# Recurrence: the two waits at one instruction listed in the other order (h on VectorE, turn of v on TensorE)

**Profiler page.** One profiled execution on the slowest core, in us unless ns is written; L12 is line 12 of the kernel. 1 busy time (PEld: TensorE's weight loads), 2 busy tenths in 40 slices (PEclk: granted clock), 3 DMA queues, 4 the chain that ended last, 5 costly groups with the idle time before them and its releaser, 6 DMA issues.

```text
span 1399.4 us, 100244 instructions; the slowest of 8 cores (1390.5 to 1399.4 us)
## 1 busy us (share of the span) xinstructions
PE 1375.9 (98%) x45657; PEld 1121.3 (80%) x45657; DVE 626.3 (45%) x2803; ACT 698.7 (50%) x3731; POOL 127.5 (9%) x476
## 2 busy tenths in 40 slices
PE   7998999999999999999999999999999999999999
PEld 3355776788888888888888888888888888888887
DVE  1446885344444444444444444444444444444443
ACT  2246887344444444444444444444444444444444
POOL 5004221100000000000000000000000000000000
PEclk9997999999999999999999999999999999999999
DMA  9302210000000000000000000000000000000000
GB/s 217 108 1 71 66 48 3 4 2 2 0 2 0 2 0 2 0 2 0 0 2 0 2 0 2 0 2 0 2 0 3 0 2 0 2 0 2 0 2 1
DMA packets 14209, 19.60 MB, mean 14 GB/s; under 512 B 3084, under 2 KB 11676, under 8 KB 13852
## 3 DMA queue, kind: packets, MB, share of 16 engines
q1 hardware_dynamic: 14108, 18.46, 4.8%
HBM read 11.34 MB, written 1.02 MB: 9 GB/s over the span
## 4 chain that ended last, share of the span: by engine, by line
PE 90%; issue 1%; ACT 1%; DVE 1%; POOL 0%; POOLq 0%; DVEq 0%; ACTq 0%
PE bank L622 28%; PE bank L645 8%; PE bank L655 8%; PE bank L629 8%; PE bank L650 8%; PE bank L640 7%; PE bank L587 6%; PE bank L635 5%; PE bank L951 2%; PE bank L594 2%; PE bank L925 2%; PE bank L965 2%; PE bank L580 1%; PE bank L973 1%; ACT q_stack L1100 1%
## 5 line engine op out<-in xcount | busy, mean ns | idle before, releaser
L622 PE MATMUL bank<-wh,hs 128*16 128x68 f32 (+7 forms) x15840 | 433.3, 250 | 0.5 <-DVE hs L788 0.3
L769 DVE TENSOR_SCALAR sel<-kc,behind 128x8 f32<-128x8 f32 x495 | 114.3, 231 | 423.5 <-ACT over L744 423.5
L622 PEld LDWEIGHTS bank<-wh,hs 128*16 128x16 f32 (+3 forms) x15840 | 294.4, 99 | 10.8 <-issue 0.5
L744 ACT ACTIVATE over<-bank 128x4 f32<-128x4 f32 x495 | 86.2, 174 | 348.0 <-PE bank L622 348.0
L629 PE MATMUL bank<-wh,hs 128*16 128x128 f32 (+3 forms) x3960 | 199.3, 273 | 0.0
L755 ACT ACTIVATE tc<-bank 128x4 f32<-128x4 f32 x496 | 85.9, 173 | 207.3 <-PE bank L640 207.3
L645 PEld LDWEIGHTS bank<-sel,rest 128*64 128x64 f32 x1980 | 105.4, 134 | 79.4 <-DVE sel L769 28.6
L788 DVE SCALAR_TENSOR_TENSOR hs<-bank,tc 128x4 f32<-128x4 f32 x496 | 80.7, 163 | 170.3 <-ACT tc L755 170.3
L748 ACT ACTIVATE rest<-bank 128x128 f32<-128x128 f32 x496 | 138.2, 279 | 33.7 <-PE bank L676 4.3
L587 PE MATMUL bank<-wx,rest 128*32 128x128 f32 (+1 forms) x4000 | 154.0, 248 | 0.6 <-issue 0.6
L655 PE MATMUL bank<-rest,sel 128*24 128x64 f32 (+3 forms) x3960 | 152.9, 226 | 0.0
(11 more groups left out here) (148 smaller groups left out, 1730.7 us busy)
## 6 DMA issues: line engine op xcount, KB each, us to landing
X<-x_dram SPq DMA_DIRECT2D x29, 250.0 KB, 10.6
q_stack<-parts SPq DMA_DIRECT2D x48, 62.0 KB, 2.6
k_stack<-parts SPq DMA_DIRECT2D x48, 62.0 KB, 2.6
wx<-w_ih_dram SPq DMA_DIRECT2D x1, 1040.0 KB
wh<-w_hh_dram SPq DMA_DIRECT2D x1, 1040.0 KB
out_dram<-rest SPq DMA_DIRECT2D x15, 64.0 KB, 1.6
X<-x_dram SPq DMA_DIRECT2D x4, 125.0 KB, 4.0
kc<-consts_dram SPq DMA_DIRECT2D x1, 282.0 KB, 16.7
```

The lines of the kernel that those rows point to most:

```text
L622: made.append(nc.tensor.matmul(bank[32 * s:32 * s + m, 0:n], hs[:, at:at + m], wh[:, s, half, cols], start=False, stop=True, skip_group_ch ...
L769: nc.vector.tensor_scalar(sel[tt][:, ROW * nxt:ROW * (nxt + 1)], const(K_PICK)[:, ROW * tt:ROW * (tt + 1)], behind[:, 0:1], 0.5, ALU.is_gt ...
```

**Timings so far.**

- median of 3 runs: 1400.83 us (1399.2 to 1402.27)
- the profiled execution: 1401.19 us
- its span, slowest core: 1399.4 us (cores 1390.5 to 1399.4)
- granted clock of TensorE: 0.990 on the slowest core, 0.996 as the median of the second die
- PE, ACT, DVE busy: 98%, 50%, 45% of the span
- h on VectorE: from 259.1 to 1396.8 us, 496 times

**Computes.**

```python
def step(carry, x_t):
    h, c = carry
    sel_in = jnp.concatenate([h, c, x_t], axis=-1)
    logits = sel_in @ W_sel.T + b_sel
    onehot = jax.nn.one_hot(jnp.argmax(logits, axis=-1), Sx, dtype=x_t.dtype)
    g_all = jnp.einsum('bi,sgi->bsg', x_t, W_ih) + jnp.einsum('bh,sgh->bsg', h, W_hh) + b_ih + b_hh
    g = jnp.einsum('bsg,bs->bg', g_all, onehot)
    i, f, g, o = jnp.split(g, 4, axis=-1)
    c2 = sigmoid(f) * c + sigmoid(i) * tanh(g)
    h2 = sigmoid(o) * tanh(c2)
    return (h2, c2), h2
```

**Patch.** At two instructions that wait for two semaphores, the two calls that ask for the waits change places. The semaphores, their values and all instructions stay as they are. At the turn of v the wait for v now stands ahead of that for sel; at h the wait for the tanh and the turned o stands ahead of that for GpSimd's addition, which only the first step of a group has.

```diff
@@ cell, TensorE
                     if t:
+                        pe.wait_ge(s_v, t - max(0, gone - 1))
                         pe.wait_ge(s_sel, t - max(0, gone - 1))
-                        pe.wait_ge(s_v, t - max(0, gone - 1))
                         made = turn_v(chosen_c(t), vv, which)
@@ lstm_dve, VectorE
+                    dve.wait_ge(s_hin, 2 * (t + 1))
                     if tt == 0 and t >= RING:
                         dve.wait_ge(s_add, t // GROUP - 1)
-                    dve.wait_ge(s_hin, 2 * (t + 1))
                     nc.vector.scalar_tensor_tensor(seq_slots(hs, slot(t + 1), 1)[:, 0, :], chosen_o(t), 0.5, tc[:, :], ALU.add, ALU.mult
                                                    ).then_inc(s_h if t + 1 < T else s_last, 1)
```

**Effect.** New time over old: 0.9942, so faster.

The changed kernel took 1392.07 us (median of 6 runs) against 1400.31 us for the kernel before beside it: ratio 0.9942, 95% interval 0.9927 to 0.9958, that is 5.9 to 10.2 us less. Times in microseconds are medians of all runs; the ratio and its interval leave out the slow runs, in which the cores of a die or of both showed a lower granted clock (here one of each kernel, 1411.74 and 1432.44 us). Both profiles hold the same number of instructions (100,244), and on VectorE, ScalarE and GpSimd they stand in the same order.

A forecast was written before the change was run, and what follows sets the result against it. The recurrence was taken to bound the kernel: 496 dependent steps of about 2.3 us, 1,140 of 1,399.4 us. Saving 7.3 us at h and nothing at the turn of v gave 1393.4 us, range 1388.5 to 1400.0.

The forecast's parts named there:

- the order of the waits sets the delay: At h on VectorE: start 0.03 us after the tanh's end with one wait, 0.10 with the late wait listed last of two.
- The size, 122 x 0.06 us = 7.3 us: At h: the swap saves 0.06 to 0.07 us in each of 122 steps, 7.3 us in all.
- the product with h would follow at once: On TensorE: the product with h starts 0.06 us after h ends, so it follows an earlier h at once.
- the turn of v would start 0.06 us earlier: Turn of v (L645): it starts 0.12 us after v ends and may start 0.06 us earlier.
- this half is worth nothing: Swap at the turn of v: worth nothing, at most 0.02 us in 495 steps, as the next turn waits for u.
- The way to the other side: TensorE treats the order oppositely: turn of v 0.06 us later, 30 us over 495 steps, 1,423 us; slower given 0.06.

**Why the prediction was right, and where its terms were off.**

The main cause: at h on VectorE, a wait that ends late costs about 0.07 us more when it is listed last of two than when it is listed first, as the wait listed last is carried by an instruction of its own ahead of h. h lies on the chain that closes every step. In the first steps of a group, h started 0.108 us after the tanh's end before the change and 0.036 us after it, and the step fell from 2.354 to 2.282 us. With 122 such steps that is 8.8 us; the change measured 0.9942 of the kernel before (0.9927 to 0.9958), 8.1 us less. With h's waits swapped alone the kernel took 1392.57 us, 0.9945 (0.9927 to 0.9964), all of the gain within the intervals.

The steps of the prediction:

- That the order of the waits sets the delay, read off by comparing steps with one and two waits at h (0.03 against 0.10 us), was right. That comparison had a gap: first steps also differ in their other work on TensorE and GpSimd. Two runs closed it. A long-fulfilled wait listed ahead of the tanh's wait in the other 366 steps took the kernel to 1427.88 us, 1.0203 (1.0177 to 1.0229). The same 366 waits listed behind it took 1391.32 us, 0.9932 (0.9906 to 0.9958), no more than the changed kernel.
- The size, 122 x 0.06 us = 7.3 us, was a little low. The mean over the steps is 0.072 us and gives 8.8 us. The timeline's rows are rounded to 0.01 us, and the sum took the lower end of 0.06 to 0.07. (1400.83 less 7.3 is 1393.5; the forecast says 1393.4.)
- That the product with h would follow at once was right: it started 0.06 us after h's end before and after, so that all of the gain at h became time.
- That the turn of v would start 0.06 us earlier was wrong in size. It started 0.03 us earlier in the fourth steps of a group, 0.01 in the third, and no earlier in the first two. The prediction took the cost at h on VectorE over to TensorE, and there the order is worth less. In the first two, the products that TensorE prepares for the next group run until about then (in the changed kernel's second step, L580's products run from 809.47 to 809.71 and the turn starts at 809.64); that this is what holds it there was not tried by a run.
- That this half is worth nothing was right, and for the reason given: the turn of u behind it started 0.05 us after u's end before and after. With the turn of v's waits swapped alone the kernel took 1400.4 us, 1.0001 (0.9987 to 1.0015). The way to the other side, TensorE taking the order the other way round, is ruled out by the same run: the turn of v came no later in any kind of step.

The traces also show how two waits become instructions, in a record that the timeline leaves out: EVENT_SEMAPHORE, an instruction that only waits. At h there is one in each of the 122 first steps, before the change and after it. By the semaphores in the records, in the kernel before it waits for that of the tanh and the turned o, and h itself for that of GpSimd's addition; in the changed kernel it is the other way round. So the wait listed first stays with the instruction, and the one listed last goes into an instruction of its own ahead of it. The record at h, first in a step of the kernel before where the tanh ended at 811.27 and h started at 811.37, then in a step of the changed kernel where the tanh ended at 808.09 and h started at 808.12. It took 21 ns in both; the last times of a line are its start:

```profile
L787 DVEq EVENT_SEMAPHORE  x1: 21/21/21, 811.3 to 811.3; - x1
```

```profile
L787 DVEq EVENT_SEMAPHORE  x1: 21/21/21, 807.6 to 807.6; - x1
```

On the mean over the first steps of the kernel before, this instruction started 0.037 us after the tanh's end and took 0.021 us, and h started 0.069 us after its start, 0.106 us in all. In the changed kernel it ran 0.51 us before the tanh's end, and h, which now waits for the tanh itself, started 0.033 us after that end. The added time thus lies between the late event and h. How it divides between the engine's parts was not measured. "Perfetto Trace Analysis" of the Trainium skill, section "Identifying Dependency Chains", says that instructions waiting on several engines may have EventSemaphore instructions put in ahead of them for the further conditions. The trace agrees: when 366 waits were added, their number at h rose from 122 to 488, in either order.

The turn of v on TensorE is built the same way, and shows why it gained less. With sel listed first, the separate instruction waited for v: in the fourth steps it started 0.039 us after v's end and took 0.051 us, and the turn started 0.115 us after v's end. With v listed first it waited for sel and was over before v ended, and the turn started 0.085 us after v's end. The page's releaser changed with it, from sel or none (28.6 and 21.1 us of idle time) to v (45.3 us), though v ended after sel in both. So a releaser that had been done for some time can stand in place of a later one.

**What to carry to other kernels.**

Where an instruction of VectorE on the critical chain waits for two semaphores in a kernel programmed by hand, list first the one that is expected to end last; here that was worth 0.07 us each time that h ran, and a fulfilled wait listed behind it cost nothing. Look for the place by comparing the same instruction in steps with one and with two waits, by a releaser that had long been done, or by an EVENT_SEMAPHORE record that starts just before the instruction. Where another wait ends later just behind, as the wait for u did behind the turn of v, the order is worth nothing: with the turn's waits swapped alone the time stayed at 1.0001 of the kernel before.

**What the runs showed of the hardware beyond that.**

A wait that was fulfilled long before is not free when it is listed ahead of a late one. With 366 such waits, none on anything late, each step that had one became 0.069 us longer on the mean, though VectorE was only 44% busy and sat idle before h for about 0.4 us each time. Idle time ahead of h did not hide the extra instruction, since the late wait was the one that went into it: it started 0.036 to 0.044 us after the tanh's end, and h 0.066 us after its start. With the same waits listed last, the extra instruction ran 0.49 us before the tanh's end, within the idle time, and cost nothing.
